# The seven products from the second iteration on, with the T sums split anew and the down stage's first tiles earlier

**Profile.** How to read it: one execution, slowest core, us unless ns; L and a number is a source line. 1 busy time by engine, 2 the same in 40 slices (tenths; PEclk the granted TensorE clock), 3 DMA queues, 4 the chain that set the end, 5 groups by cost and what they waited for, 6 DMA issues and landing times.

```text
span 494.0 us, 6071 instructions
## 1 busy us (share of the span) xinstructions
PE 473.8 (96%) x2169; PEld 382.3 (77%) x2169; DVE 269.1 (54%) x413; ACT 173.0 (35%) x275; POOL 249.4 (50%) x233
## 2 busy tenths in 40 slices
PE   7999999999899999999999897999999999999995
PEld 7878767676578788888888786887888888888884
DVE  3788997689876633535535551424875312213453
ACT  6569655233322343343352412224023333231000
POOL 4435799679655878788878221113123333333010
PEclk9999999999999999999999999999999999999999
DMA  8310243001100202111211126664111110000111
GB/s 289 142 61 26 82 155 110 0 1 43 44 0 1 86 1 85 42 44 54 74 42 43 42 72 168 171 174 138 43 34 33 40 43 6 2 0 0 65 42 64
DMA packets 32473, 31.66 MB, mean 64 GB/s; under 512 B 15552, under 2 KB 25792, under 8 KB 32448
## 3 DMA queue, kind: packets, MB, share of 16 engines
q1 hardware_dynamic: 32448, 31.34, 20.8%
HBM read 27.06 MB, written 4.26 MB: 63 GB/s over the span
## 4 chain that ended last, share of the span: by engine, by line
PE 67%; SPq 9%; DVE 9%; issue 6%; POOL 5%; DMA 2%; ACT 2%; POOLq 0%; DVEq 0%; ACTq 0%
PE ps L1252 8%; PE ps L1251 8%; SPq L398 8%; PE ps L922 7%; PE ps L924 7%; PE ps L923 7%; PE ps L1142 6%; PE ps L1141 6%; PE ps L1143 6%; PE ps L1283 4%; PE ps L1281 4%; DVE xn L1297 2%; POOL RH L470 1%; DVE yg L1451 1%; PE ps L930 1%
## 5 line engine op out<-in xcount | busy, mean ns | idle before, releaser
L1251 PE MATMUL ps<-AH,GU 128*128 128x512 f32 (+1 forms) x184 | 69.7, 382 | 0.0
L1252 PE MATMUL ps<-AL,GU 128*128 128x512 f32 (+1 forms) x184 | 69.3, 380 | 0.0
L922 PE MATMUL ps<-AH,WH 128*128 128x512 f32 (+1 forms) x160 | 60.5, 378 | 1.0 <-POOL WL L442 0.6
L924 PE MATMUL ps<-AH,WL 128*128 128x512 f32 (+1 forms) x160 | 58.9, 368 | 0.0
L923 PE MATMUL ps<-AL,WH 128*128 128x512 f32 (+1 forms) x160 | 58.9, 368 | 0.0
L620 POOL TENSOR_TENSOR FL<-gbuf,FH 128x512 fp32r<-128x512 f32 x22 | 28.5, 1294 | 50.2 <-ACT FH L903 50.2
L922 PE MATMUL ps<-WH,AH 128*128 128x512 f32 x112 | 44.1, 393 | 5.1 <-DVE AL L1591 3.7
L1646 DVE SCALAR_TENSOR_TENSOR gbuf<-ps,oscale,gbuf 128x512 f32<-128x512 f32 x22 | 16.5, 751 | 55.9 <-PE ps L1252 55.9
L924 PE MATMUL ps<-WH,AL 128*128 128x512 f32 x112 | 43.6, 389 | 0.0
L923 PE MATMUL ps<-WL,AH 128*128 128x512 f32 x112 | 43.6, 389 | 0.0
L611 POOL TENSOR_TENSOR WL<-wraw,WH 128x1024 fp32r<-128x1024 f32 x6 | 14.9, 2484 | 54.3 <-ACT WH L887 44.0
(11 more groups left out here) (203 smaller groups left out, 1086.8 us busy)
## 6 DMA issues: line engine op xcount, KB each, us to landing
wraw<-w_stream SPq DMA_DIRECT2D x25, 512.0 KB, 3.3
GU<-gu_table SPq DMA_DIRECT2D x64, 88.0 KB, 2.5
out<-xr SPq DMA_DIRECT2D x8, 256.0 KB, 2.0
xr<-x_rows SPq DMA_DIRECT2D x3, 512.0 KB, 6.8
oraw<-oct_raw SPq DMA_DIRECT2D x1, 1056.0 KB, 9.6
wraw<-w_out SPq DMA_DIRECT2D x2, 512.0 KB, 3.4
DN<-dn_table SPq DMA_DIRECT2D x32, 32.0 KB, 1.9
gu_table<-tpos SPq DMA_DIRECT2D x2, 352.0 KB, 3.2
```

What stands on the lines that cost most here:

```text
L922: pe.matmul(out_ap, sH, mH, start=start, stop=False)
L924: return pe.matmul(out_ap, sL, mH, start=False, stop=stop)
L1251: pe.matmul(bank, w, AH[:, t, tokens], start=t == 0, stop=False)
L1252: mm = pe.matmul(bank, w, AL[:, t, tokens], start=False, stop=t == KT - 1)
```

**Old kernel.**

- median of 3 runs: 496.81 us (496.22 to 497.16)
- profiled execution: own time / span: 495.75 us / 494.0 us
- PE busy: 473.8 us (96%) x2169
- DVE / ACT / POOL busy: 269.1 / 173.0 / 249.4 us
- granted clock, whole span: 0.998
- chain that ended last: PE 67%, SPq 9%, DVE 9%, issue 6%, POOL 5%
- SPq L398 (GU loads) in that chain: 8%

**Reference program.**

```python
h2 = rmsnorm(h, ln2_w)
mlp = silu(h2 @ gate_w.T) * (h2 @ up_w.T) @ down_w.T      # gate_w, up_w: 1792 x 512, down_w: 512 x 1792
x = layernorm(x + h + mlp)
...
gate, up = oct_ternary_linear(xp, w_gate), oct_ternary_linear(xp, w_up)
out = oct_ternary_linear(silu(gate) * up, w_down)
```

**Patch.** QUAD0 goes from 2 to 1: iteration 1 is done by seven products too, so the T sums have to be ready one iteration earlier. POOL makes the x sums of the first half of the tokens, DVE those of the second half and all of T and TL. One more down block (index 21) is loaded before the GU loads, and the following ones stand after 8, 24, 40 and 56 of them (before: after 16, 32, 48, 64 and 64). In the last pair, the first two hidden blocks used to be split (AL) in one go, all four pieces, late in `up_pair`; now two pieces are made right after u2 of `gate_pair` and two right after u2 of `up_pair` (`between`).

```diff
-QUAD0 = 2
+QUAD0 = 1
@@ sync @@
-            for n in range(IN_BLOCKS + 2, FIRST_DOWN + 2):
+            for n in range(IN_BLOCKS + 2, FIRST_DOWN + 3):
                 load_w(n)
...
-            for g in range(OCT // 2):
-                for i in (2 * g, 2 * g + 1):
-                    for k in range(OCT):
-                        load_gu(i, k)
-                load_w(FIRST_DOWN + 2 + g)
-            load_w(STREAM - 1)
+            for i in range(OCT):
+                for k in range(OCT):
+                    load_gu(i, k)
+                if i % 2 == 0:
+                    load_w(FIRST_DOWN + 3 + i // 2)
@@ gpsimd @@
+            weight_sums(QUAD0, 0)
             rstd_of(1, TILES - 1, sq2, r2)
             residual(pool, TILES - 1)
-            pool.wait_ge(lo2, TILES)
-            for kt in range(2, KT):
-                pool.tensor_tensor(hraw[:, 6 + kt, :], f(AH[:, kt, :]), f(AL[:, kt, :]), ALU.add
-                                   ).then_inc(x_high, 1)
-            pool.wait_ge(x_low, 2)
-            pool.wait_ge(x_high, 2)
-            pool.tensor_tensor(t_sum(2), x_sum(B22), x_sum(B12), ALU.subtract).then_inc(t3_made, 1)
-            split_w(IN_BLOCKS + 2)
-            split_w(IN_BLOCKS + 3)
...
-            t_lo_of(0, 1)
-            t_lo_of(2, 2)
...
-            weight_sums(QUAD0, 0)
+            pool.wait_ge(lo2, CPB)
+            for part in (B11, B21):
+                pool.tensor_tensor(x_sum(part), f(AH[:, part[0]:part[1], half(0)]), f(AL[:, part[0]:part[1], half(0)]),
+                                   ALU.add).then_inc(x_first_half, 1)
             pair_lo(QUAD0, 0)
             weight_sums(QUAD0, 1)
@@ scalar @@
             gate(0, 0)
             hi_of(act, TILES - 1, tr2, hi2, ps[7])
             gate(0, 1)
-            gate(0, 2)
-            next_w_hi(0, 0)
-            gate(0, 3)
-            next_w_hi(0, 1)
-            gate(1, 0)
-            t_hi_of(0, t_dve, 1)
-            t_hi_of(2, t3_made, 1)
-            gate(1, 1)
-            t_hi_of(1, t_dve, 2)
-            t_hi_of(3, t_dve, 3)
-            q_hi_of(QUAD0, 0, None)
-            gate(1, 2)
-            pair_w_hi(QUAD0, 0, up_ps, 4 * QUAD0 - 1)
-            gate(1, 3)
+            q_hi_of(QUAD0, 0, None)
+            gate(0, 2)
+            t_hi_of(0, 1)
+            t_hi_of(1, 2)
+            pair_w_hi(QUAD0, 0, up_ps, 4 * QUAD0 - 1)
+            t_hi_of(2, 3)
+            t_hi_of(3, 4)
+            gate(0, 3)
...
+            act.wait_ge(x_made, 2)
+            first_h_hi(1)
             pair_gates(t, False)
             copy_p1(t, 1)
+            first_h_hi(0)
             first_down_hi(0)
-            act.wait_ge(x_low, 2)
-            first_h_hi(0)
-            first_h_hi(1)
             first_down_hi(1)
@@ tensor @@
-            for r in range(4):
-                gate_up(1, r)
...
                 if opening:
                     pe.wait_ge(unit, 4 * t - 2 + 2 * s)
-                    pe.wait_ge(t_lo_pool, 2)
-                    pe.wait_ge(t_lo_dve, 2)
...
                 product(A, *w(0), *x(B11), True).then_inc(p1_ps, 1)
+                if opening:
+                    pe.wait_ge(t_lo, 1)
                 product(B, *q(1), *xt(1), True).then_inc(p6_ps, 1)
+                if opening:
+                    pe.wait_ge(t_lo, 2)
                 product(C, *q(0), *xt(0), True).then_inc(p5_ps, 1)
                 pe.wait_ge(u2_made, p + 1)
+                if opening:
+                    pe.wait_ge(t_lo, 3)
                 product(B, *q(2), *xt(2), False).then_inc(p7_ps, 1)
...
+                if opening:
+                    pe.wait_ge(t_lo, 4)
                 product(E, *w(2), *xt(3), True).then_inc(p4_ps, 1)
...
-                pe.wait_ge(h_lo, 2 * (hf + 1))
+                pe.wait_ge(h_lo, 4)
@@ vector @@
             make_unit(0, 0)
             lo_of(dve, TILES - 1, hi2, lo2, ps[7])
-            make_unit(0, 1)
...
-            for kt in range(2):
-                dve.tensor_tensor(hraw[:, 6 + kt, :], f(AH[:, kt, :]), f(AL[:, kt, :]), ALU.add).then_inc(x_low, 1)
-            make_unit(0, 2)
...
-            dve.tensor_tensor(t_sum(0), x_sum(B12), x_sum(B11), ALU.subtract).then_inc(t_dve, 1)
-            make_unit(0, 3)
...
-            dve.tensor_tensor(t_sum(1), x_sum(B22), t_sum(0), ALU.subtract).then_inc(t_dve, 1)
...
-            dve.tensor_tensor(t_sum(3), x_sum(B21), t_sum(1), ALU.subtract).then_inc(t_dve, 1)
-            make_unit(1, 0)
...
-            make_unit(1, 1)
-            t_lo_of(1, 3)
-            make_unit(1, 2)
-            t_lo_of(3, 4)
-            make_unit(1, 3)
+            for part in (B12, B22):
+                dve.tensor_tensor(x_sum(part), f(AH[:, part[0]:part[1], half(1)]), f(AL[:, part[0]:part[1], half(1)]),
+                                  ALU.add).then_inc(x_made, 1)
+            make_unit(0, 1)
+            dve.wait_ge(x_made, 2)
+            dve.wait_ge(x_first_half, 2)
+            dve.tensor_tensor(t_sum(0), x_sum(B12), x_sum(B11), ALU.subtract).then_inc(t_made, 1)
+            dve.wait_ge(t_made, 1)
+            dve.tensor_tensor(t_sum(1), x_sum(B22), t_sum(0), ALU.subtract).then_inc(t_made, 1)
+            dve.tensor_tensor(t_sum(2), x_sum(B22), x_sum(B12), ALU.subtract).then_inc(t_made, 1)
+            dve.wait_ge(t_made, 3)
+            dve.tensor_tensor(t_sum(3), x_sum(B21), t_sum(1), ALU.subtract).then_inc(t_made, 1)
+            make_unit(0, 2)
+            t_lo_of(1)
+            t_lo_of(0)
+            make_unit(0, 3)
+            t_lo_of(2)
+            t_lo_of(3)
...
-            gate_pair(NJ // 2 - 1)
-            up_pair(NJ // 2 - 1, first_h)
+            gate_pair(NJ // 2 - 1, lambda: first_h_lo(1))
+            up_pair(NJ // 2 - 1, lambda: first_h_lo(0))
```

More of the change, by code:

```diff
@@ L215, in build @@
         h_hi, h_lo, down_used = sem("h_hi"), sem("h_lo"), sem("down_used")
-        x_low, x_high, t_dve, t3_made, t_hi = (sem(n) for n in ("x_low", "x_high", "t_dve", "t3_made", "t_hi"))
-        t_lo_pool, t_lo_dve = sem("t_lo_pool"), sem("t_lo_dve")
+        x_first_half, x_made, t_made, t_hi, t_lo = (
+            sem(n) for n in ("x_first_half", "x_made", "t_made", "t_hi", "t_lo"))
         q_step, q_made, q_hi, q_lo = sem("q_step"), sem("q_made"), sem("q_hi"), sem("q_lo")
@@ L492, in _, with weight_sums @@
             split_w(2)
+            def weight_sums(t, s):
+                w = wraw[:, pair_slot(s), :]
+                a11, a12, a22, a21 = (w[:, 2 * P * i:2 * P * (i + 1)] for i in range(4))
+                n = 2 * t + s + IN_BLOCKS
+                pool.wait_ge(w_in[pair_slot(s)], 16 * (t + w_loads(IN_BLOCKS + s)))
+                pool.wait_ge(q_lo, pair_of(t, s))
+                pool.tensor_tensor(Q[:, 0, :], a21, a22, ALU.add)
+                pool.tensor_tensor(Q[:, 2, :], a11, a21, ALU.subtract).then_inc(q_step, 1)
+                pool.wait_ge(q_step, 2 * pair_of(t, s) + 1)
+                pool.tensor_tensor(Q[:, 1, :], a22, Q[:, 2, :], ALU.subtract).then_inc(q_step, 1)
+                pool.wait_ge(q_step, 2 * pair_of(t, s) + 2)
+                pool.tensor_tensor(Q[:, 3, :], a12, Q[:, 1, :], ALU.subtract).then_inc(q_made, 1)
             done = [SP_SERIES]
@@ L554, in _ @@
                     split_w(IN_BLOCKS + k - 3)
+            weight_sums(QUAD0, 0)
             rstd_of(1, TILES - 1, sq2, r2)
             residual(pool, TILES - 1)
-            pool.wait_ge(lo2, TILES)
-            for kt in range(2, KT):
-                pool.tensor_tensor(hraw[:, 6 + kt, :], f(AH[:, kt, :]), f(AL[:, kt, :]), ALU.add
-                                   ).then_inc(x_high, 1)
-            pool.wait_ge(x_low, 2)
-            pool.wait_ge(x_high, 2)
-            pool.tensor_tensor(t_sum(2), x_sum(B22), x_sum(B12), ALU.subtract).then_inc(t3_made, 1)
-            split_w(IN_BLOCKS + 2)
-            split_w(IN_BLOCKS + 3)
-            def t_lo_of(i, hi):
-                pool.wait_ge(t_hi, hi)
-                pool.tensor_tensor(TL[:, i], t_sum(i), f(TH[:, i]), ALU.subtract).then_inc(t_lo_pool, 1)
-            t_lo_of(0, 1)
-            t_lo_of(2, 2)
[L575 to L587, removed]
+            pool.wait_ge(lo2, CPB)
+            for part in (B11, B21):
+                pool.tensor_tensor(x_sum(part), f(AH[:, part[0]:part[1], half(0)]), f(AL[:, part[0]:part[1], half(0)]),
+                                   ALU.add).then_inc(x_first_half, 1)
             def pair_lo(t, s):
@@ L786, in next_w_hi, with t_hi_of @@
                 act.activation(WH[:, slot, :], wraw[:, slot, :], ACT.Copy).then_inc(w_hi, 1)
-            gate(0, 0)
-            hi_of(act, TILES - 1, tr2, hi2, ps[7])
-            gate(0, 1)
-            gate(0, 2)
-            next_w_hi(0, 0)
-            gate(0, 3)
-            next_w_hi(0, 1)
-            def t_hi_of(i, ready, count):
-                act.wait_ge(ready, count)
+            def t_hi_of(i, made):
+                act.wait_ge(t_made, made)
                 act.activation(TH[:, i], t_sum(i), ACT.Copy).then_inc(t_hi, 1)
@@ L824, in pair_gates @@
```

(71 more changed lines are left out.)

**Predicted.** TensorE was taken to bound the kernel where the change acts, through its matmuls and idle stretches. Savings of 7.7 us less a new wait of about 4 us gave -3.7 us: 493.1 us, range 490.3 to 495.6.

**Effect.** The edit hardly moved the run time (-0.47%).

| | before | after |
|---|---|---|
| median in the same session (20 runs each) | 497.87 us | 495.06 us |
| ratio after / before | | 0.9953, 95% interval 0.9935 to 0.9971 |
| profiled execution: own time / span | 495.75 / 494.0 us | 496.09 / 494.4 us |
| granted clock over the span | 0.998 | 0.991 |

The change makes the kernel 0.47% faster, 2.3 us (1.4 to 3.2 us). The medians lie 2.8 us apart; the differences in this text are those of the ratios. One of the 20 executions of the kernel before took 1689.17 us and is in its median but not in the ratio; without it the median is 497.85 us. The two profiled executions can't show this by their spans: the one after had TensorE's clock at half speed twice while it worked, the one before never.

The account below looks back on a forecast made before the run.

Parts of the forecast that it names:

- 12 matmuls fewer, 2.7 us less: Iteration 1: it needs 84 matmuls in place of 96, so 12 x 0.227 = 2.7 us go.
- The opening's wait for u2 costs about 4 us: Opening: u2 is ready near 173.5 us, TensorE stands at 169.1, so it waits about 4 us.
- ten DVE operations: Opening, before the first u2: two x sums, four T, four TL; five at 1.22 us, five about 2.4, 18.1 us.
- the TL semaphores before it: Opening, before u2: part of TensorE's wait of about 4 us was expected here.
- the old 0.6 us wait for weights: Opening, at 165.42 us: TensorE's wait for iteration 1's weights was to go, 0.6 us.
- The waits of 3.0 and 1.4 us at the down stage go: Down stage: loading ahead of 16 GU loads removes 3.0 us at the third pair; the earlier AL split removes 1.4.
- Split inside the last pair, in DVE's idle time, which takes away the 1.4 us wait: Last pair: the first down tiles' AL is made in DVE's idle time, so the down stage's 1.4 us wait goes.
- What an idle stretch costs is its length: TensorE's waits, tacit in the sum: each counted at its length, such as about 4 us in the opening.

**Why the prediction was too hopeful.**

The forecast was 3.7 us faster; measured are 2.3 us (ratio 0.9953, interval 0.9935 to 0.9971). The absolute time forecast was 493.1 us, in a range of 490.3 to 495.6; the median came out at 495.06 us, while the kernel before stood at 497.87 us in that session and at 496.81 us in the three runs that the forecast started from, which is 1.1 us of the 2.0 us miss.

**The main cause of the measured gain is the order of the loads.** Before, weight block 21 was issued behind 16 GU loads, which took SyncE 11.0 us. ACT got these weights at 304.5 us and only then made AH, DVE made AL from that, and TensorE stood idle for 3.0 us at the third pair of hidden blocks (3.2 us over the pitch of 0.227). With the load order alone put into the kernel before, it took 493.27 us, 0.82% less (0.67 to 0.98). The rest of the change is worth nothing or less: with the earlier products and the new T preparation alone, the kernel was 0.30% slower (0.05 to 0.55), and with the load order and the earlier split of the first hidden blocks it took 493.65 us, no less than with the load order alone.

Point by point:

- *12 matmuls fewer, 2.7 us less.* Right: PE has 2157 matmuls in place of 2169, at 0.227 us between starts.
- *The opening's wait for u2 costs about 4 us, as ten DVE operations run one after the other, half of them slowed by POOL.* Right in cause and size. The ten took 17.9 us (18.1 forecast), and the two waits together cost 3.9 us over the pitch: 1.37 for the weights, 2.51 for u2. I had expected it at u2 and at the TL semaphores before it, and counted the old 0.6 us wait for weights as gone; a longer one for POOL's WL took its place, and PE shows no wait at TL. In size this did no harm, as DVE's queue sets when u2 comes, and the wait for weights only takes its share of the same delay. With the last TL and one unit moved behind u2, the gap before the fourth product fell from 2.74 to 1.01 us.
- *The waits of 3.0 and 1.4 us at the down stage go.* Right, and worth more by starts than by the idle time shown: 3.2 and 1.6 us. (I had written that ACT makes the AL of the third pair; ACT makes AH, and DVE makes AL from it.)
- *"Split inside the last pair, in DVE's idle time, which takes away the 1.4 us wait."* **This is the step that failed.** The old wait went, but the place wasn't free. In the trace before, DVE was idle for 1.96 us between u2 and u3, and two pieces of 512 elements take 1.3 us while POOL idles; but POOL was at work there, with 2.40 us of QL and 1.85 of WL. Beside them the pieces took 4.0 us (and could only start 1.01 us after u2, when ACT had made AH), u3 came 3 us later, and PE's last product waited 1.9 us over the pitch. The earlier split gives 1.6 and takes 1.9: nothing. With the pieces moved behind the gate pair, where POOL idles, they took 1.29 us and the wait was gone, at 493.52 us, ratio 0.9929 to the kernel before. The trace of the kernel before had shown POOL's two operations in that place; I had used the contention for the ten operations of the opening and not for these two. The Trainium skill, "SBUF — State Buffer", section "Who interferes with whom", says that a DVE instruction with two SBUF inputs contends with a GpSimd instruction that reads SBUF, and its section "Summary: rules for kernel authors" that the second of the two to issue blocks until the first has finished. The trace agrees in kind: DVE's two pieces, 4.0 us long, end at 275.65 us, just after POOL's two operations end at 275.10, and POOL's WL was slowed as well, from 1.85 to 2.29 us.
- *What an idle stretch costs is its length.* This was tacit in the sum, and it probably missed. In all three profiled kernels with the 2.3 us wait for u2 the granted clock fell to 1.2 GHz within 1.7 us of its end; the four others had no drop there. It cost 1.6 us where it came in the changed kernel. Over the runs whose clock is on record, the kernels with that wait have a mean granted clock of 0.9928 (38 runs), those without it 0.9951 (46 runs); the difference of 0.0023 is 1.1 us of a 494 us span. That the wait brings it on is what this points to; it isn't proven, since no run changed the wait's length alone, other drops came by themselves, and one of the 38 runs has a clock of 1.000, so no drop at all.

Together: 9.06 us of matmuls and gaps stood before and 6.46 stand after, 2.6 us gained. From the forecast's 3.7 one gets there by taking off the 1.9 us of the failed step; the gains counted came out 0.6 us larger by starts, the opening's cost 0.1 smaller and a later short wait 0.1 shorter. Less about 1 us for the clock, which is an estimate from the mean clocks above, 1.6 us are left, inside the measured 1.4 to 3.2.

What stays open: with the AL pieces moved the kernel gained only 1.2 us on the changed one where its trace says 1.9, and the load order alone gained 4.1 us where its trace says 3.2. Both are within what the intervals allow, and no run tells whether there is more to it.

**What to carry to other kernels.**

When a change moves several things, price each alone: here a new order of weight loads carried all the gain, and the seven products one iteration earlier, with what they need, made the kernel 1.5 us slower (0.2 to 2.7). Put small DVE work into an idle slot only after looking at what POOL does in the same microseconds; in 2 us of idle time, 1.3 us of work became 4.0 us, because POOL was at work. And an engine that must have its input at once (u2, which lets TensorE go on) should have nothing queued ahead of it that is needed only later.

**What the runs showed of the hardware.**

While TensorE's granted clock was at 1.2 GHz, starts were 0.43 us apart for 512 columns in place of 0.227, for 3.6 us in the changed kernel's opening. The Trainium skill, "TensorE: Matmul & The Clock Gate", section "Wait — 56ns, not 53.3ns?", has 426.7 and 215.7 ns for the two clocks; the first is met here to the hundredth, and at the full clock it is 0.227 us in this kernel. A wait was neither needed nor enough for a fall. In the changed kernel the clock also fell near 34.8 us, with no wait before it, right behind 16 matmuls of 4 columns that took 1.94 us (the kernel before has the same 16 and kept the full clock). And the execution before idled 3.05 us up to 309.15 us and kept the full clock afterwards,

```profile
306.00:310.00 4.00, 0.95 (x5) 1.00 0.62 145
310.00:314.00 4.00, 4.00 (x19) 1.00 0.75 214
```

while the kernel with only the earlier products and their T preparation ran at 1.2 GHz from the end of a shown wait of 2.50 us, at 313.18 us:

```profile
310.00:314.00 4.00, 1.50 (x6) 0.87 0.56 142
314.00:318.00 4.00, 4.00 (x14) 0.70 0.75 224
```

Mean clocks of single runs lay between 0.986 and 1.000 and the time moved with them: the changed kernel took 492.03 us at 0.998, and 496.82 and 496.97 us at 0.988. That is more than the change did. A single profile can't judge a change of half a per cent; the gaps between starts say where the time went, and some twenty runs how much it was.
